# One predicated copy and one maximum over both PSUM banks of a head, and two exponentials over two banks each per pair

**Profile.** The page is one execution under the profiler, slowest core; times in us unless marked ns, Lnnn a source line. Parts: engine busy times, 40 slices in busy tenths (PEclk is TensorE's granted clock), DMA queues, the critical chain, the costliest instruction groups (busy, mean ns, idle before and its releaser), DMA issues.

```text
span 2662.2 us, 52130 instructions
## 1 busy us (share of the span) xinstructions
PE 2384.2 (90%) x15748; PEld 1937.2 (73%) x15749; DVE 1491.2 (56%) x4324; ACT 1142.0 (43%) x2104; POOL 1339.3 (50%) x1812
## 2 busy tenths in 40 slices
PE   4799999999999999999999999999999999985998
PEld 4577777777777777777777777777777777764776
DVE  3556665555555556665555555556665555542564
ACT  0344434444444444344444444444444444432554
POOL 2344445555445544455555445544455555441676
PEclk9799999999999999999999999999999999997999
DMA  2434444333444444444333433444444334333453
GB/s 71 89 81 96 96 96 96 90 87 73 82 83 82 85 90 96 96 96 95 90 80 78 83 83 80 88 91 96 96 96 95 88 81 78 82 66 103 167 186 106
DMA packets 149556, 245.89 MB, mean 92 GB/s; under 512 B 35090, under 2 KB 90770, under 8 KB 149522
## 3 DMA queue, kind: packets, MB, share of 16 engines
q1 hardware_dynamic: 136852, 211.93, 37.5%
q0 software_dynamic: 12672, 33.58, 3.5%
HBM read 58.72 MB, written 52.43 MB: 42 GB/s over the span
## 4 chain that ended last, share of the span: by engine, by line
PE 66%; DVE 15%; issue 11%; POOL 3%; SPq 2%; DMA 2%; ACT 1%; DVEq 1%; POOLq 0%; ACTq 0%
PE ffn_bank L1166 18%; PE ffn_bank L1290 17%; PE score_bank L1307 8%; PE score_bank L1250 6%; PE mix_bank L1323 6%; DVE cn_l L902 2%; DVE row_max L974 2%; PE score_bank L1188 2%; PE score_bank L1166 2%; DVE score_bank L968 2%; POOL probs L578 2%; DVE x L938 2%; PE ffn_bank L1425 1%; DVE q_l L925 1%; PE mix_bank L1211 1%
## 5 line engine op out<-in xcount | busy, mean ns | idle before, releaser
L578 POOL TENSOR_SCALAR_AFFINE_SELECT probs<-probs 128x768 f32<-128x768 f32 (+1 forms) x768 | 517.1, 711 | 348.9 <-ACT probs L682 348.9
L682 ACT ACTIVATE probs<-score_bank 128x512 f32<-128x512 f32 (+1 forms) x1024 | 463.8, 568 | 372.3 <-PE score_bank L1307 372.3
L1290 PE MATMUL ffn_bank<-w,hidden 128*128 128x256 f32 x2048 | 493.3, 379 | 0.8 <-ACT hidden L665 0.8
L968 DVE COPY_PREDICATED score_bank<-wraps,score_bank 128x254 f32<-128x254 uint32 x1024 | 385.1, 422 | 157.8 <-PE score_bank L1250 148.0
L1250 PE MATMUL score_bank<-k_stack,q_pad 96*128 96x256 f32 (+1 forms) x2048 | 362.6, 302 | 46.9 <-DVE row_max L974 30.7
L1290 PEld LDWEIGHTS ffn_bank<-w,hidden 128*128 128x128 f32 x2048 | 365.4, 189 | 43.6 <-ACT hidden L665 1.2
L1250 PEld LDWEIGHTS score_bank<-k_stack,q_pad 96*128 96x128 f32 x2048 | 315.9, 202 | 102.6 <-DVE row_max L974 31.8
L974 DVE TENSOR_REDUCE row_max<-score_bank 128x2 f32<-128x258 f32 x1024 | 386.4, 420 | 0.0
L665 ACT ACTIVATE hidden<-ffn_bank,b_col 128x512 f32<-128x512 f32 x256 | 176.2, 688 | 414.5 <-PE ffn_bank L1166 414.5
L996 DVE COPY ctxT<-mix_bank 128x512 f32<-128x512 f32 x128 | 88.5, 692 | 462.2 <-PE mix_bank L1323 462.2
L1307 PE MATMUL score_bank<-q_pad,k_stack 98*128 98x512 f32 (+1 forms) x1024 | 302.5, 417 | 0.8 <-DVE row_max L974 0.5
(11 more groups left out here) (191 smaller groups left out, 3811.4 us busy)
## 6 DMA issues: line engine op xcount, KB each, us to landing
q_pad<-q_h SPq DMA_DIRECT2D x512, 128.0 KB, 2.4
k_stack<-k_h SPq DMA_DIRECT2D x512, 64.0 KB, 2.0
q_pad<-q_l SPq DMA_DIRECT2D x256, 128.0 KB, 2.4
attended<-shape_constants SPq DMA_DIRECT2D x32, 544.0 KB, 10.1
x_in<-in_L_attn_x SPq DMA_DIRECT2D x32, 512.0 KB, 4.2
k_stack<-k_l SPq DMA_DIRECT2D x256, 64.0 KB, 2.0
hidden<-attended SPq DMA_DIRECT2D x18, 512.0 KB, 4.0
ctxT<-attended SPq DMA_DIRECT2D x8, 512.0 KB, 4.0
```

Source lines behind the costliest of these rows:

```text
L578: done = nc.gpsimd.affine_select(out=part, in_=part, compare_op=ALU.is_ge, fill=0.0, base=0 if sign == 1 else WINDOW - P, pattern=[[0, n], ...
L682: nc.scalar.activation(probs[:, p % 4, 4 * P * kc:4 * P * kc + n], score_bank[kc][:, 0:n], ACT.Exp, scale=SCALE).then_inc(exp_done, 1)
L968: nc.vector.copy_predicated(keys[:, :, 0:P - 1], wraps[:, 0:P - 1].unsqueeze(1).broadcast_to([P, 2, P - 1]), keys[:, :, P + 1:2 * P]).then ...
L1290: last = mm(ffn_bank[t // 2][:, D * (t % 2):D * (t % 2) + D], hidden[:, m, P * t:P * t + P], w2[:, m, :], start=m == 0, stop=m == NM - 1)
```

**Old kernel.**

| quantity | before |
|---|---|
| median of 3 runs | 2663.3 us (2662.14 to 2664.7) |
| the profiled execution's own time | 2663.95 us |
| its span in the profile | 2662.2 us |
| busy: TensorE, its weight loads | 2384.2 us (90%), 1937.2 us (73%) |
| busy: VectorE, ScalarE, GpSimd | 1491.2 (56%), 1142.0 (43%), 1339.3 us (50%) |
| chain that ended last | PE 66%, DVE 15%, issue 11%, POOL 3%, ACT 1% |
| predicated copies (L968) | 1024, 385.1 us busy |
| row maxima (L974) | 1024, 386.4 us busy |
| exponentials (L682) | 1024, 463.8 us busy |

**Task.**

```python
x = x + attn_layer(layernorm(x))   # _L0_attn_ref, below
x = x + expert_layer(layernorm(x))
# inside attn_layer, x of 32 x 512 x 256:
band = (j > i) | (i - j > WINDOW)            # WINDOW = 128
bias = jnp.where(band, NEG_INF, 0.0)
q = (h @ Wq + bq).reshape(B, L, 16, 16)      # k, v alike
scores = jnp.einsum('blhd,bmhd->bhlm', q, k) * scale + bias
attn = jax.nn.softmax(scores, axis=-1)
ctx = jnp.einsum('bhlm,bmhd->blhd', attn, v).reshape(B, L, D)
x = x + ctx @ Wo + bo
x = x + gelu(layer_norm(x) @ W1 + b1) @ W2 + b2
```

**Modification.** The four score banks become one PSUM tensor. A head's two predicated copies become one over both banks, and its two maxima one. A pair's four exponentials (512, 512, 512 and 256 columns, each waiting for one matmul) become two (1024 and 768 columns, each waiting for two matmuls). Semaphore counts follow, so that the next pair's matmul into a bank waits for the exponential over that bank and its neighbour.

```diff
--- before.py
+++ after.py
@@ -107,7 +107,8 @@
             return ctx.enter_context(nc.semaphore(name))
 
 
-        score_bank = [ctx.enter_context(nc.psum_tensor(f"score_bank{i}", [P, 512], F32)) for i in range(4)]
+        score_banks = ctx.enter_context(nc.psum_tensor("score_bank", [P, 4 * 512], F32))
+        score_bank = [score_banks[:, 512 * i:512 * i + 512] for i in range(4)]
         ffn_bank = [ctx.enter_context(nc.psum_tensor(f"ffn_bank{i}", [P, 512], F32)) for i in range(2)]
         mix_bank = [ctx.enter_context(nc.psum_tensor(f"mix_bank{i}", [P, 512], F32)) for i in range(2)]
         input_bank = score_bank[0:2]
@@ -225,13 +226,13 @@
         s_ready = counted("s_ready", NH)
         max_done = counted("max_done", NH)
         no_keys = counted("no_keys", 2)
-        merged = counted("merged", 2 * NH)
+        merged = counted("merged", NH)
         parts_done = counted("parts_done", 2)
         maxT_ready = counted("maxT_ready", 2)
         maxT_done = counted("maxT_done", 2)
         max_rows = [counted(f"max_rows{i}", 32) for i in range(2)]
         sT_ready = counted("sT_ready", NPAIR * NT)
-        exp_done = counted("exp_done", NPAIR * NT)
+        exp_done = counted("exp_done", NPAIR * 2)
         probs_ready = counted("probs_ready", NPAIR)
         ctx_ready = counted("ctx_ready", 4)
         ctx_saved = counted("ctx_saved", 4)
@@ -568,7 +569,7 @@
             def masks(b):
                 for p in range(NPAIR):
 
-                    until(pool, exp_done, b, NT * (p + 1))
+                    until(pool, exp_done, b, 2 * (p + 1))
                     apart(pool, "Pool")
                     blocks = probs[:, p % 4, 0:12 * P].rearrange("p (a h q) -> p a h q", h=2, q=P)
                     same, after = blocks[:, :, 0, :], blocks[:, :, 1, :]
@@ -673,14 +674,15 @@
                 nc.scalar.activation(maxT[:, :], mix_bank[half][0:16, :], ACT.Copy).then_inc(maxT_done, 1)
 
             def exps(b, p):
-                for kc in range(NT):
-                    until(act, sT_ready, b, NT * p + kc + 1)
-                    if kc == 0 and p >= 4 and p % 2 == 0:
+                for half in range(2):
+                    until(act, sT_ready, b, NT * p + 2 * half + 2)
+                    if half == 0 and p >= 4 and p % 2 == 0:
 
                         until(act, ctx_ready, b, p // 2 - 1)
-                    n = 4 * P if kc < NT - 1 else 2 * P
-                    nc.scalar.activation(probs[:, p % 4, 4 * P * kc:4 * P * kc + n], score_bank[kc][:, 0:n],
-                                         ACT.Exp, scale=SCALE).then_inc(exp_done, 1)
+                    n = 8 * P if half == 0 else 6 * P
+                    nc.scalar.activation(probs[:, p % 4, 8 * P * half:8 * P * half + n],
+                                         score_banks[:, 1024 * half:1024 * half + n], ACT.Exp, scale=SCALE)\
+                        .then_inc(exp_done, 1)
 
             def weights_out():
                 for i in range(NE):
@@ -962,17 +964,13 @@
                     nc.vector.memset(score_bank[2 * (h % 2)][:, 0:P], MASKED).then_inc(no_keys, 1)
                     until(dve, no_keys, b, NO_KEYS.index(h) + 1)
                     apart(dve, "DVE")
-                for u in range(2):
-                    keys = score_bank[2 * (h % 2) + u][:, :].rearrange("p (t k) -> p t k", t=2)
-
-                    nc.vector.copy_predicated(keys[:, :, 0:P - 1],
-                                              wraps[:, 0:P - 1].unsqueeze(1).broadcast_to([P, 2, P - 1]),
-                                              keys[:, :, P + 1:2 * P]).then_inc(merged, 1)
-                for u in range(2):
-                    keys = score_bank[2 * (h % 2) + u][:, :].rearrange("p (t k) -> p t k", t=2)
-                    until(dve, merged, b, 2 * h + u + 1)
-                    last = nc.vector.tensor_reduce(row_max[:, 2 * u:2 * u + 2, h], keys[:, :, 0:P + 1], AX_X, ALU.max)
-                last.then_inc(max_done, 1)
+                both = slice(1024 * (h % 2), 1024 * (h % 2) + 1024)
+                keys = score_banks[:, both].rearrange("p (t k) -> p t k", t=NT)
+
+                nc.vector.copy_predicated(keys[:, :, 0:P - 1], wraps[:, 0:P - 1].unsqueeze(1).broadcast_to([P, NT, P - 1]),
+                                          keys[:, :, P + 1:2 * P]).then_inc(merged, 1)
+                until(dve, merged, b, h + 1)
+                nc.vector.tensor_reduce(row_max[:, :, h], keys[:, :, 0:P + 1], AX_X, ALU.max).then_inc(max_done, 1)
 
             def max_split(b, half):
                 until(dve, max_done, b, 8 * half + 8)
@@ -1177,7 +1175,7 @@
             def input_transposes(b):
                 if not (isinstance(b, int) and b == 0):
 
-                    until(pe, exp_done, b - 1, NT * (NPAIR - 1) + 2)
+                    until(pe, exp_done, b - 1, 2 * (NPAIR - 1) + 1)
                 until(pe, n1_ready, b, 1)
                 transpose_rows(normed, input_bank, nT_ready)
 
@@ -1301,7 +1299,7 @@
                     if p == 0:
                         until(pe, max_done, b, NH - 1 + kc // 2)
                     else:
-                        until(pe, exp_done, b, NT * (p - 1) + kc + 1)
+                        until(pe, exp_done, b, 2 * (p - 1) + kc // 2 + 1)
                     q1 = min(P * (kc + 2), L)
                     n = q1 - P * kc
                     mm(score_bank[kc][:, 0:2 * n].rearrange("p (h q) -> p h q", h=2),
```

**Outcome.** Run time went up by 1.1%.

| quantity | before | after |
|---|---|---|
| median | 2662.72 us (4 runs, 2660.54 to 2664.7) | 2692.8 us (4 runs, 2689.63 to 2693.34) |
| span of the profiled execution | 2662.2 us | 2691.6 us |
| mean granted clock of TensorE | 0.957 | 0.953 |
| instructions | 52130 | 48314 |
| VectorE, ScalarE busy | 1491.2, 1142.0 us | 1475.3, 1121.9 us |

The change makes the kernel slower by 30.1 us: ratio 1.0111, 95% interval 1.0093 to 1.0128. VectorE and ScalarE were busy for 15.9 and 20.1 us less, and the end came later.

A forecast was written before the change was run, and what follows sets the result against it. TensorE was taken to set the pace in most of the head loop, the exponentials to be on the path in the transposed-score stage. VectorE zero; 0.44 us over 31 batches, 13.6 us, less a little: about +12, 2675 us (2658 to 2690).

The forecast's parts named there:

- a few hundredths of a microsecond, so I count VectorE as zero: Head loop, VectorE: one copy and one maximum take 1.38 us against 1.41, plus the maximum's wait for the copy; net zero.
- a single down-projection part stands between two pairs: Transposed-score stage, pairs 1 to 2, 4 to 5, 6 to 7: TensorE about 0.22 us later at each.
- the last such wait: Pairs 6 to 7: partly hidden, since the final context product waits for GpSimd's masks, which run 4.03 us without a gap.
- one term of the wait: Narrow gaps: two matmuls left for TensorE instead of the last one, about 0.22 us later, one 512-column matmul.
- both end near 1354.7: Pair 4's exponentials: the first of two ends near 1354.04, and the last ends near 1354.7 in both kernels.
- a little for ScalarE's shorter total: Taken off the 13.6 us loss over 31 batches because ScalarE's total gets shorter, leaving about +12 us.
- 0.44 less a little: Loss per batch in the transposed-score stage: 2 x 0.22 = 0.44 us, less what ScalarE's shorter total gives back.

**Why the prediction was right in direction and too small.**

In what follows, a batch's transposed-score stage runs from its first pair of heads to the transposes of the context; between two pairs TensorE does parts of the down projection and context products, and a gap between two pairs is narrow where only a single part stands there (1.6 to 1.7 us from pair to pair before the change; 1-2, 4-5 and 6-7). "The heads" is the stretch of each batch in which the scores and their row maxima are made.

**The cause.** The kernel is 30.1 us slower mainly because an exponential over two PSUM banks starts only when both matmuls into them are done and gives both banks back only at its end, so the next pair's matmuls wait in the narrow gaps. The idle time of the transposed-score weight loads that ended on an exponential rose from 20.9 to 71.2 us, and the stage grew by 0.76 us in each of 30 batches, 22.8 us. With the exponentials joined and VectorE as before, the kernel took 26.5 us more than before, the stage again 0.77 per batch longer; with the copies and maxima joined and the exponentials as before, it took 3.2 us more (95% interval 0.3 to 5.6) and the stage did not grow. With the down-projection parts moved so that only the narrow gap 6-7 was left, the same change made the stage 0.09 us longer per batch and the kernel 11.9 us, most of it outside the stages.

**Right: joining the copies and the maxima brings nothing.** The prediction said that two 254-column copies overlap, so that one copy of 508 columns and one maximum of 516 take as long as the four instructions. Measured: 1.42 us per head from start to end against 1.41, and 1.33 against 1.33 from one head to the next. VectorE's busy time, in which an overlap counts once, fell by 15.9 us although the work does not end earlier: the maximum now waits some 0.03 us for its copy, 17.6 us idle over the 512 heads, where two overlapping pairs of instructions left no gap. The step "a few hundredths of a microsecond, so I count VectorE as zero" held.

**Right: where the exponentials lose.** It placed the loss where a single down-projection part stands between two pairs, and counted the last such wait as hidden behind GpSimd's masks. The three gaps grew by 0.25 us each, the gap behind each of the first two by 0.09, and no other. In before, in after, and with the first two, the last two or all exponentials joined, the last context product started 0.12 to 0.13 us after the last mask ended, so what counts is when pair 6 starts and when its exponentials end. Right too was one term of the wait: the third and the fourth matmul now wait for one exponential, so two are left behind it and not one. That was put at 0.22 us and measured 0.23 (pair 6 starts 2.02 us after the end of pair 4's last exponential with one left, 2.25 with two).

**Wrong: the end of a pair's last exponential, taken as unchanged.** The prediction had the exponentials of a pair end at the same time in both kernels ("both end near 1354.7"), so that the one more matmul was all that was lost in a gap, and it then took off a little for ScalarE's shorter total. In fact the last exponential ends later. The first exponential starts 0.23 us later, since it waits for one more matmul (0.77 us after the pair's first matmul instead of 0.54), and the two joins save ScalarE only 0.12 (1.73 us for two against 1.85 for four). So the last one ends 2.50 us after the pair's start instead of 2.39: 0.11 later. With the matmul that makes 0.34 us per gap instead of 0.22: pair 6 starts 4.75 us after pair 4 instead of 4.41. The same 0.11 comes once more at pair 6, whose last exponential releases the last masks. So a batch's loss is 2 x 0.34 + 0.11 = 0.79 us, measured in the stage 0.76, where the prediction had 0.44 less a little. The runs with one join each bear it out: with the first two banks alone joined the last exponential ended 0.17 later and pair 6 started 0.17 later, with the last two alone it ended 0.06 earlier, one more matmul was left, and pair 6 again started 0.17 later.

On the durations the Trainium skill, ScalarE: Activation LUTs, section What ACT_TABLE_LOAD costs, states 186 ns + 0.833 ns per column with immediate scale and bias, and that back-to-back ones overlap by about 93 ns. An estimate from that page is 1039 ns at 1024 columns and 826 at 768; the trace has 1027 and 803, so it agrees within 3%. By the same page a join would save 186 - 93 = 93 ns, an estimate; the trace has 0.12 us for two joins, 0.06 each, which is less.

**Left out: the first batch and what a longer batch brings with it.** The first batch has no down-projection parts, so four of its seven gaps are narrow before the change (1.18 to 1.64 us), and these grew by 0.66 to 0.96 us each; from its pair 0 to its last context product it took 24.12 us against 20.35, 3.8 us more. Part of that is the clock: 13.0 us of it were at the lower clock against 5.8, and the kernel with VectorE alone changed, whose exponentials are as before, took 21.40 us there with 9.6 at the lower clock. The profiled spans differ by 29.4 us: 30 x 0.76 = 22.8 in the stages of batches 1 to 30, 3.8 in the first batch, 0.8 in the last, 27.4 together. What is left, 2.0 us, is the sum of +3.7 in the heads of batches 1 to 30 (28.76 to 28.88 each) and -1.7 at the start, in the last batch's heads and in the expert part. No run took the heads' 0.12 us apart. It goes with the time per batch at the lower clock, 4.44 to 5.35 us, but the kernel with VectorE alone changed had 28.80 at 4.44, the one with all exponentials joined 28.74 at 5.12, and the one with the first two banks joined 28.96 at the same 5.12, so it stays open.

The forecast of 2675 us (2658 to 2690) counted 0.44 us per batch less a little; with 0.68 at two gaps, 0.11 at pair 6, and 3.8 for the first batch it would have been 30 x 0.79 + 3.8 = 27.5 us, 2691.

**What to carry to other kernels.**

Joining two instructions over two PSUM banks saves only the part of their fixed cost that did not overlap (here 0.06 us per join), and doubles the grain at which the banks come free and at which the reader may start. Where the writer is held by the reader, work out two things: when the reader's last instruction ends (the later start, less what the joins save), and how many writes are left behind it. Then look at the gaps between the groups one by one: the wide gaps here hid both, the narrow ones paid both. When a third engine works through a queue that ends the stage, find the instruction that starts its last unbroken run, since here that start, and not the sum of the waits, set the end.

**What the runs showed that was not expected.**

- Moving three down-projection parts (one from behind pair 0 to behind pair 1, one from pair 6 to 4, one from pair 7 to 6), with no other change, cost 25.1 us (2688.23 against 2663.12), although it widened two of the three narrow gaps: one more part of 0.86 us stood ahead of pair 6, pair 6 started 0.8 us later, and GpSimd's masks followed it.
- The share of time at the lower clock went with the length of a batch, in kernels that were longer for different reasons; no run shows which of the two drives the other. Before and the VectorE change alone had 4.44 us per batch at batches of 72.68 and 72.72 us, the last two banks joined 4.78 at 73.05, the first two 5.12 at 73.39, all exponentials 5.12 at 73.42; after and the unchanged kernel with moved parts both had 5.35 at 73.57, the changed one with moved parts 5.46 at 73.81. The low stretches came once per batch and lasted 3.4 or 6.8 us: of batches 1 to 30, 9 had the longer kind before and 17 after. The windows of the trace show the shift in the granted clock (before, then after; us, busy times, granted clock, DMA share, GB/s):

```profile
500.00:1000.00 500.00, 460.29 (x3142) 375.60 (x3145) 290.11 (x821) 220.61 (x402) 259.42 (x361) 0.97 0.42 88
```

```profile
500.00:1000.00 500.00, 461.87 (x3051) 371.84 (x3044) 287.38 (x604) 209.40 (x282) 249.57 (x346) 0.96 0.41 90
```

- Little came of the added low-clock time, 30 x 0.91 = 27 us: the heads, in which all of it falls, grew by 3.7 us in those 30 batches, and in the kernel with the exponentials alone joined, with 0.68 us more of it per batch than before, they did not grow (28.74 against 28.76).
